# The phases of the Fourier lots worked out later: one reciprocal late in the middle stage, one in the back transforms

**Profile.** One profiled execution on the slowest core, in us unless ns is written; L12 is line 12 of the kernel. 1 busy time (PEld: TensorE's weight loads), 2 busy tenths in 40 slices (PEclk: granted clock), 3 DMA queues, 4 the chain that ended last, 5 costly groups with the idle time before them and its releaser, 6 DMA issues.

```text
span 6090.9 us, 80275 instructions
## 1 busy us (share of the span) xinstructions
PE 5425.3 (89%) x27160; PEld 3996.2 (66%) x27160; DVE 3585.3 (59%) x6883; ACT 1854.0 (30%) x2880; POOL 782.2 (13%) x613
## 2 busy tenths in 40 slices
PE   7798897988979889798898988989899898998988
PEld 4584865848658486575856758567585674856747
DVE  7554575546755467464674655646556475564754
ACT  2321413224142241422314223242332423314232
POOL 0200302003020030200202002030120301203011
PEclk9899998999989999899998999999999999999989
DMA  8358093681936819267192762927629186291852
GB/s 201 100 149 225 22 268 85 162 212 26 266 83 169 205 32 264 79 184 190 48 257 70 203 171 69 247 59 212 162 75 246 54 217 157 81 245 49 222 151 83
DMA packets 1382049, 913.38 MB, mean 150 GB/s; under 512 B 31640, under 2 KB 1276904, under 8 KB 1375336
## 3 DMA queue, kind: packets, MB, share of 16 engines
q1 hardware_dynamic: 1381608, 907.70, 57.4%
HBM read 454.59 MB, written 452.98 MB: 149 GB/s over the span
## 4 chain that ended last, share of the span: by engine, by line
issue 86%; POOL 10%; PE 2%; POOLq 0%; DVE 0%; ACT 0%; DVEq 0%; ACTq 0%
POOL area L901 2%; POOL area L897 2%; POOL area L905 2%; POOL area L915 2%; POOL area L909 1%; POOL area L947 1%; PE ps L740 1%; PE ps L680 0%; PE ps L681 0%; PE ps L696 0%; PE ps L697 0%; PE ps L627 0%; PE ps L728 0%; PE ps L646 0%; POOLq L900 0%
## 5 line engine op out<-in xcount | busy, mean ns | idle before, releaser
L897 POOL TENSOR_TENSOR area<-area 128x512 f32<-128x512 f32 (+1 forms) x96 | 128.1, 1334 | 4422.9 <-ACT area L805 4422.9
L740 PE MATMUL ps<-blk_o,area 98*128 98x128 f32 x6144 | 692.4, 275 | 0.0
L740 PEld LDWEIGHTS ps<-blk_o,area 98*128 98x128 f32 x6144 | 688.6, 192 | 0.0
L498 PE MATMUL ps<-image,band 128*128 128x384 f32 x1536 | 629.1, 491 | 0.0
L500 PE MATMUL ps<-image,band 128*128 128x381 f32 x1536 | 616.8, 483 | 0.0
L499 PE MATMUL ps<-image,band 128*128 128x381 f32 x1536 | 616.8, 483 | 0.0
L1151 DVE COPY area<-ps 128x512 f32<-128x512 f32 x128 | 125.4, 1017 | 807.2 <-PE ps L596 807.2
L1106 DVE SCALAR_TENSOR_TENSOR image<-ps,rstd,image 128x768 f32<-128x768 f32 x384 | 387.9, 1010 | 323.6 <-PE ps L500 323.6
L1109 DVE BATCH_NORM_STATS2 yparts<-image 128x6 f32<-128x384 f32 x1024 | 522.4, 552 | 17.5
L1285 DVE TENSOR_TENSOR image<-image,ps 128x1024 f32<-128x1024 f32 x384 | 469.1, 1222 | 105.4 <-PE ps L740 82.6
L499 PEld LDWEIGHTS ps<-image,band 128*128 128x128 f32 x1536 | 292.1, 190 | 203.2
(11 more groups left out here) (186 smaller groups left out, 9002.8 us busy)
## 6 DMA issues: line engine op xcount, KB each, us to landing
y_px<-image SPq DMA_DIRECT2D x512, 384.0 KB, 5.1
out<-image SPq DMA_DIRECT2D x256, 768.0 KB, 7.5
image<-x SPq DMA_DIRECT2D x192, 768.0 KB, 9.3
area<-y_px SPq DMA_DIRECT2D x96, 1024.0 KB, 12.5
area<-y_px SPq DMA_DIRECT2D x128, 512.0 KB, 9.0
area<-x SPq DMA_DIRECT2D x64, 768.0 KB, 8.4
x_px<-area SPq DMA_DIRECT2D x224, 192.0 KB, 3.1
area<-x_px SPq DMA_DIRECT2D x256, 128.0 KB, 2.5
```

Of the source, the lines that this page charges most:

```text
L498: mm(o, band[:, 1, :], x, start=True, stop=False)
L740: last = mm(o[:, :, :, i], turned[0:T, (2 * v + bank) * (w // 2) + i, :], blk_o[0:T, c:c + m, :], start=i == 0, stop=True, skip_group_chec ...
```

**Starting point.**

| what | value |
|---|---|
| time, median of three runs | 6096.11 us (6075.84 to 6098.14) |
| profiled execution, its own time / span | 6093.12 us / 6090.9 us |
| TensorE busy (matmul) | 5425.3 us, 89% of the span |
| VectorE / ScalarE / GpSimd busy | 3585.3 / 1854.0 / 782.2 us |
| reciprocal of a lot, L1159 | 96 of 3370 ns, 323.5 us |
| granted TensorE clock, mean | 0.943 |

**Task.**

```
x = x + conv3x3_depthwise_shared(groupnorm(x))
v = groupnorm(x);  x1 = mix(v, conv1_w)                 # 192 -> 48 channels
x_0, x_05, x_1 = x1[:, :16], x1[:, 16:32], x1[:, 32:48]
Fre = frft2d(x_05, 0.5);   mag, pha = abs(Fre), angle(Fre)
mag_out = mix(conv3x3(mag * mask1) * mask1 + mix(mag * mask2) * mask2);  pha_out = mix(pha)
ifrft = abs(frft2d(mag_out * exp(i * pha_out), -0.5))
fre = rfft2(x_1);  mo, po = mix(abs(fre)), mix(angle(fre))
x_1o = irfft2(mo * exp(i * po))
x = x + mix(concat([mix(x_0), ifrft, x_1o]), conv2_w)   # 48 -> 192 channels
```

**Patch.** The two reciprocals of the Fourier lots leave their place ahead of the first box. `inverse(4)` goes to where `signs(4)` stood, behind `whole(1)`; `inverse(5)` goes behind the last product of the frft slices, followed by both `signs`. `tangent(4)` and `tangent(5)` move accordingly on GpSimd. Their arctangents move from ScalarE's middle stage into the slot of `back_1(1)`. The turns and mixes of units 4 to 6, the fractions, the sines and the imaginary products of slices 4 and 5 each move one slot later in the back transforms. No operation is added or dropped.

```diff
@@ -703,15 +703,15 @@
                     back_1(u)
                     if u >= 1 and u != PAIRS:
                         back_2(u - 1)
-                    if u == 1:
+                    if u == 2:
                         turn_unit(4)
-                    if u == 2:
+                    if u == 3:
                         mix_unit(4)
                         turn_unit(5)
-                    if u == 3:
+                    if u == 4:
                         turn_unit(6)
                         mix_unit(5)
-                    if u == 4:
+                    if u == 5:
                         mix_unit(6)
                 back_2(2 * PAIRS - 1)
                 pe.wait_ge(S["back_copied"], n * PAIRS + PAIRS)
@@ -851,8 +851,6 @@
                 magnitude(5)
                 turned_out(1)
                 turned_out(2)
-                arctan(4)
-                arctan(5)
                 turned_out(3)
                 for j in range(4):
                     sine(j)
@@ -876,10 +874,13 @@
                     back_1_out(u)
                     if 1 <= u < PAIRS:
                         back_squares(u - 1)
-                    if 1 <= u <= 3:
-                        turned_out(3 + u)
-                    if u in (5, 6):
-                        sine(u - 1)
+                    if u == 1:
+                        arctan(4)
+                        arctan(5)
+                    if 2 <= u <= 4:
+                        turned_out(2 + u)
+                    if u in (6, 7):
+                        sine(u - 2)
                     if u == PAIRS + 2:
                         act.wait_ge(S["abs_sum"], n * PAIRS + PAIRS)
                         nc.scalar.activation(cat[:, C0:2 * C0, :], cat[:, C0:2 * C0, :], ACT.Sqrt).then_inc(S["abs_done"], 1)
@@ -928,16 +929,16 @@
                 corner(3)
                 square_sum(4)
                 square_sum(5)
-                tangent(4)
-                tangent(5)
                 fraction(0)
                 fraction(1)
+                tangent(4)
                 fraction(2)
                 z_im(0)
                 z_im(1)
                 fraction(3)
                 z_im(2)
                 z_im(3)
+                tangent(5)
                 corner(4)
                 corner(5)
 
@@ -949,10 +950,10 @@
 
                 for u in range(PAIRS):
                     abs_sum(u)
-                    if u in (2, 3):
-                        fraction(u + 2)
-                    if u in (4, 5):
-                        z_im(u)
+                    if u in (3, 4):
+                        fraction(u + 1)
+                    if u in (5, 6):
+                        z_im(u - 1)
 
         @block.vector
         def _(dve):
@@ -1236,8 +1237,6 @@
                 signs(3)
                 phase(2)
                 phase(3)
-                inverse(4)
-                inverse(5)
                 box_out(0)
                 mixed_out(0)
                 box_out(1)
@@ -1246,7 +1245,7 @@
                 mixed_out(1)
                 box_out(3)
                 whole(1)
-                signs(4)
+                inverse(4)
                 conv_out(0)
                 mixed_out(2)
                 whole(2)
@@ -1258,6 +1257,8 @@
                 conv_out(2)
                 z_re(2)
                 z_re(3)
+                inverse(5)
+                signs(4)
                 signs(5)
                 phase(4)
                 phase(5)
```

**After the run.** New time over old: 1.0065, so slower.

| what | before | changed |
|---|---|---|
| time, median of six runs each | 6093.41 us (6072.8 to 6108.37) | 6123.34 us (6118.55 to 6142.89) |
| ratio to before, 95% interval | | 1.0065 (1.0045 to 1.0085) |
| profiled execution, its own time / span | 6093.12 / 6090.9 us | 6118.94 / 6116.8 us |
| TensorE busy (matmul) | 5425.3 us | 5382.8 us |
| granted TensorE clock of the profiled execution, mean | 0.943 | 0.951 |

The changed kernel is slower by 0.65%, some 40 us or 2.5 us per image by the ratio and 30 us between the medians; the two profiled executions stand 25.9 us apart, 1.6 us per image. TensorE does the same 27160 matmuls and, at a higher mean granted clock, is busy for less, yet the span is longer: the time is in gaps of its queue.

What follows compares the result with a forecast made beforehand. TensorE was taken to set the pace, through its queue's idle time between plane transforms and `back_1(8)`. Per image -1.06 + 2.2 + 3.5 = 4.6 us, 74 us in all, gave 6168 us, range 6125 to 6200.

Steps and rivals of the forecast that it cites:

- Middle stage: two waits of TensorE for VectorE vanish: Middle stage: with the reciprocals gone, TensorE's waits of 0.40 and 0.66 us vanish; gain 1.06 us per image.
- Turn of unit 4: late phases hold it up: Back transforms: arctangents with a 1.28 us table load behind the first squares delay the phases; loss 2.2 us per image.
- `back_1(8)`: the last product comes too late: End of frft slices: sines one 3.46 us slot later, with a table reload, delay the product; loss 3.5 us per image.
- All that follows is chained to TensorE: Behind `back_1(8)`: later work follows TensorE, so the 4.6 us per image carries through to 74 us in all.
- the two table loads: ScalarE in the back transforms: loads of 1.28 us each, one for the moved arctangents, one for the moved sines.

**Why the prediction was right and where it was wrong.**

The kernel became slower, as forecast, and mainly for the reason forecast: the last imaginary product, moved one slot later, now ends after TensorE has run out of frft transforms, and `back_1(8)`, the first back transform of the Fourier planes, has to wait for it. The wait is 2.86 us per image, 42.9 us over 15 recorded waits. With only the sines and products of the last two slices put back to their former slots, the changed kernel took 6076.81 us instead of 6123.34; with only these moved in the kernel before, the time went from 6089.19 to 6147.96 us. The size was forecast too large: 4.6 us per image and 6168 us in all, against 1.6 us per image between the traces (2.5 us by the ratio of the times) and a median of 6123.34 us, a little below the forecast range's lower end of 6125 us.

Point by point:

- **Middle stage: two waits of TensorE for VectorE vanish; forecast -1.06 us, measured -1.65 us.** Both waits went away as said. The forecast took only the two idle times, 0.40 and 0.66 us. From start to start, TensorE lost 0.56 us around the first and 0.88 us around the second (starts at 2545.09, 2546.09 and 2547.41 us, less the 0.44 us in which four transposes follow each other without a wait), since in these rows the durations of matmuls overlap where none waits. The rest, 0.2 us, fits the clock: this stretch has 6.43 us per image at 1.2 GHz instead of 6.86, and in the image of the rows the first half of the first mix, begun at 1.2 GHz and ended at 2.4, took 1.51 us before and takes 1.20 us now. That TensorE's other matmuls there run back to back, as the forecast says, does not hold throughout: a wait of 1.18 us for ScalarE stands ahead of the second turn, but it is the same before and after.
- **Turn of unit 4: late phases hold it up; forecast +2.2 us, measured +0.92 us of wait and some 0.6 us of clock.** This is the step that failed: a table load of 1.28 us was put ahead of the arctangents, and there is none. They run directly behind the squares, and 2.2 less 1.28 leaves the 0.92 us measured. ScalarE's loads at the arctangent fell from two to one per image (32 to 16 in all). The Trainium skill says, in "ScalarE activation tables: per-element evaluation and per-set limits", section "What a function is on this engine", that two functions of different sets are one load of 1283 ns apart and two of one set need no switch. The trace agrees: a load takes 1283 ns, and the arctangents behind the sines have none of their own. The order decides: in the kernel before, the arctangents came behind square roots and ahead of the sines, and both were loaded for. The other 0.6 us, not forecast, is a longer stretch at 1.2 GHz behind `back_1(0)`: 5.70 us per image instead of 4.48 at half the pace. With the arctangents put ahead of the squares this wait fell to 0.35 us and the kernel took 6140.25 us, no better than the changed one: this wait is not the main cause.
- **`back_1(8)`: the last product comes too late; forecast +3.5 us, measured +3.0 us.** The mechanism was right. The forecast had a second table load here, for the sines, and there is none either, but it made the term only 0.5 us too large: without it ScalarE waits 0.63 us for TensorE in the same chain. One slot of 3.46 us less the slack of 0.6 us, the plain part of the forecast, is the 2.86 us that the wait measures.
- **"All that follows is chained to TensorE", with nothing added behind `back_1(8)`.** The chain held, but 1.66 us per image came back there, 1.48 of them in the transposes. In the kernel before, the transposes run at 1.2 GHz for 3.4 us in 15 of 16 images and take 8.9 us; in the changed kernel they take 7.33 us. The forecast had no term for this.

Added up from the stretches: -1.65 + 4.73 - 1.66, with -0.42 and +0.61 for the stretches ahead, in which TensorE also waits for DMA and whose cause no run shows, gives 1.6 us per image. Of the 3.0 us forecast too many, 1.66 came back behind `back_1(8)`, 1.0 are the two table loads less the clock behind `back_1(0)`, and 0.6 the middle stage; the stretches ahead took 0.2 back.

What stays open: which part of the change takes the half clock, 1.2 GHz, out of the transposes. With the late product undone it stays out; with the late product alone it is still there in 11 of 16 images, each in one profiled execution. That points to the moved reciprocals, phases or turns; none of these was run alone, so it is not shown.

**What to carry to other kernels.**

Work that is moved one slot later in a pipeline costs one slot less the slack of its last consumer, so read that slack from the trace before moving it: here it was 0.6 us against a slot of 3.46 us. When a function moves on ScalarE, go through the order of functions around its new place and count the loads anew; a load seen ahead of it in the old place does not move with it. A useful move need not take its neighbours along: the change without the moved sines and products was worth a little (ratio 0.9984 to the kernel before, some 10 us), and these cost several times as much, 46.5 us.

**What the runs showed of the hardware that was not expected.**

- The half clock moves about between kernels that do the same matmuls. A wait of 2.86 us ahead of `back_1(8)` was followed by a fall to 1.2 GHz in none of the changed kernel's 16 images. The same wait of 2.87 us was followed by one in 4 of 16 images with only the sines and products moved, and in 12 of 16 with the arctangents placed 1.7 us earlier, at 1.3 to 1.6 us each in nine of these and 2.9 us in three. Each count is from one profiled execution. A term of that size is not settled by the length of the wait alone.
- The transposes show 0.69 us of wait ahead of them before and after the change alike, and 64 matmuls each; at a granted clock of 0.81 they took 8.91 us and at 1.00 they took 7.33 us.
- Operations of VectorE and GpSimd took longer where they ran at the same time: VectorE's first phase operation of lot 4 took 0.81 us where GpSimd's corner products were done, and 1.65 us beside the second of them, with the arctangents ahead of the squares. There GpSimd's first sum, beside VectorE's next operation, took 0.99 us instead of 0.73.
